# Six added pairs instead of four in the last head group of an attention block

**Trace summary.** How to read it: one execution, slowest core, us unless ns; L and a number is a source line. 1 busy time by engine, 2 the same in 40 slices (tenths; PEclk the granted TensorE clock), 3 DMA queues, 4 the chain that set the end, 5 groups by cost and what they waited for, 6 DMA issues and landing times.

```text
span 473.6 us, 6634 instructions; the slowest of 8 cores (472.3 to 473.6 us)
## 1 busy us (share of the span) xinstructions
PE 463.8 (98%) x2456; PEld 305.4 (64%) x2456; DVE 318.8 (67%) x541; ACT 216.5 (46%) x386; POOL 172.2 (36%) x150
## 2 busy tenths in 40 slices
PE   8899999999999999999999999999999999999997
PEld 8667887687778555544454445443434798888885
DVE  4745658778758888775787677753977876636453
ACT  1454313223221366664766466567885293413210
POOL 1100000000000089876888668889793100000000
PEclk9899999999999999999999999999999999999999
DMA  7947688976035477656568504546343990000002
GB/s 175 314 165 237 182 273 250 262 262 195 0 112 156 105 156 163 131 120 134 129 133 181 115 2 91 112 91 189 114 100 93 226 326 0 1 0 0 2 0 89
DMA packets 28183, 63.78 MB, mean 135 GB/s; under 512 B 3496, under 2 KB 3560, under 8 KB 26872
## 3 DMA queue, kind: packets, MB, share of 16 engines
q1 hardware_dynamic: 26712, 52.88, 40.0%
q0 software_dynamic: 1440, 10.49, 10.9%
HBM read 40.93 MB, written 11.03 MB: 110 GB/s over the span
## 4 chain that ended last, share of the span: by engine, by line
PE 89%; DVE 3%; ACT 3%; DMA 2%; issue 1%; SPq 0%; ACTq 0%
PE bank L662 20%; PE bank L620 13%; PE bank L773 12%; PE bank L764 12%; PE bank L922 9%; PE bank L936 9%; PE bank L789 4%; DMA x_in<-in_x 2%; PE bank L839 2%; DVE mpart L1195 2%; ACT prob L1065 2%; PE bank L584 2%; PE bank L603 2%; PE bank L723 1%; PE bank L595 1%
## 5 line engine op out<-in xcount | busy, mean ns | idle before, releaser
L1195 DVE TENSOR_REDUCE mpart<-bank 128x1 f32<-128x512 f32 x256 | 160.8, 684 | 59.6 <-PE bank L620 59.1
L377 POOL TENSOR_TENSOR pair<-prob 128x512 f32<-128x512 f32 x112 | 151.2, 1412 | 77.0 <-ACT prob L1065 69.7
L1065 ACT ACTIVATE prob<-bank 128x512 f32<-128x512 f32 x256 | 132.7, 614 | 66.4 <-PE bank L764 64.1
L620 PE MATMUL bank<-ks,qs 96*128 96x512 f32 x256 | 107.2, 427 | 1.6 <-DVE mpart L1195 0.9
L764 PE MATMUL bank<-qs,ks 97*128 97x512 f32 x256 | 92.4, 408 | 1.3 <-ACT prob L1065 1.1
L620 PEld LDWEIGHTS bank<-ks,qs 96*128 96x128 f32 x256 | 47.5, 188 | 49.8 <-DVE mpart L1195 27.2
L764 PEld LDWEIGHTS bank<-qs,ks 97*128 97x128 f32 x256 | 47.5, 189 | 24.8 <-ACT prob L1065 14.9
L773 PE MATMUL bank<-prob,vs 128*32 128x512 f32 x512 | 62.1, 598 | 0.0
L560 POOL TENSOR_TENSOR rstd<-var_eps,minus_half 128x1 f32<-128x1 f32 x20 | 12.3, 615 | 128.0 <-DVE var_eps L1144 128.0
L1041 ACT ACTIVATE st<-bank,qkv_b 128x512 fp32r<-128x512 f32 x20 | 13.6, 688 | 44.7 <-PE bank L662 42.7
L773 PEld LDWEIGHTS bank<-prob,vs 128*32 128x32 f32 x512 | 13.6, 109 | 29.0 <-ACT prob L1065 14.7
(11 more groups left out here) (144 smaller groups left out, 638.8 us busy)
## 6 DMA issues: line engine op xcount, KB each, us to landing
ks<-k_dram SPq DMA_DIRECT2D x45, 256.0 KB, 6.3
pair<-pair POOLq DMA_DIRECT2D x10, 1024.0 KB, 7.6
w_raw<-in_fc_w SPq DMA_DIRECT2D x8, 1024.0 KB, 13.4
k_dram<-st SPq DMA_DIRECT2D x15, 512.0 KB, 5.3
ada<-in_ada_w SPq DMA_DIRECT2D x6, 1024.0 KB, 13.2
x_in<-in_x SPq DMA_DIRECT2D x8, 512.0 KB, 11.8
qs<-q_dram SPq DMA_DIRECT2D x12, 256.0 KB, 7.9
q_dram<-st SPq DMA_DIRECT2D x4, 512.0 KB, 6.8
```

The lines of the kernel that those rows point to most:

```text
L377: engine.tensor_tensor(pair[pair_slot(s, p)][:, j, :], prob[2 * p % RING][:, j, :], prob[(2 * p + 1) % RING][:, j, :], ALU.add).then_inc(p ...
L620: nc.tensor.matmul(mx_ps[n % NBANK][:, :], qs[s % 3][0:STACK, j, q * P:(q + 1) * P], ks[s % 2][0:STACK, j, c * CH:(c + 1) * CH], start=Tru ...
L1065: nc.scalar.activation(prob[kt % RING][:, j, :], score_bank(HG * n + j)[:, :], ACT.Exp, scale=SCALE).then_inc(exp_done, 1)
L1195: nc.vector.tensor_reduce(mpart[:, jq, c:c + 1], mx_ps[n % NBANK][:, :], AX_X, ALU.max).then_inc(mx_free, 1)
```

**Timings so far.**

| what | value |
|---|---|
| time, median of 3 runs | 478.91 us (475.39 to 523.32) |
| the profiled execution | 475.67 us, of which the span of instructions is 473.6 us |
| busy in the span: TensorE, VectorE, ScalarE, GpSimd | 463.8, 318.8, 216.5, 172.2 us |
| busy from 317 to 366 us (49 us): TensorE, VectorE, ScalarE, GpSimd | 48.2, 33.1, 36.2, 37.2 us |
| additions by GpSimd, whole kernel | 112, mean 1412 ns |

**Computes.**

```python
ssg = silu(c) @ ada_w + ada_b
h = modulate(layernorm(x, ln1_w, ln1_b), msa_shift, msa_scale)
q, k, v = split(h @ qkv_w + qkv_b, 3)            # 16 heads of 32
scores = einsum('bhqd,bhkd->bhqk', q, k) / sqrt(32)
attn = softmax(scores, axis=-1)
a = einsum('bhqk,bhkd->bhqd', attn, v)
x = x + msa_gate * (a @ proj_w + proj_b)
h = modulate(layernorm(x, ln2_w, ln2_b), mlp_shift, mlp_scale)
x = x + mlp_gate * (gelu(h @ fc1_w + fc1_b) @ fc2_w + fc2_b)
```

**Patch.** GpSimd adds all of the pairs 0 to 5 in the last head group. Pair 0 is joined to pair 1 by the accumulating DMA (before, pair 0 to pair 2). The single sums of key tiles 2, 3, 6 and 7 go, and `pair` buffers are used in turn, so pairs 4 and 5 on GpSimd and 6 and 7 on VectorE wait for a buffer's earlier use.

```diff
--- before.py
+++ after.py
@@ -132,10 +132,9 @@
 
 HEADS = range(HG)
 
-LAST_PAIRS = (0, 2, 4, 5)
-
-FINAL_PAIRS = {6: 0, 7: 1}
-FIRST_DIRECT = 2
+LAST_PAIRS = (0, 1, 2, 3, 4, 5)
+
+FINAL_PAIRS = (6, 7)
 
 
 def paired(s, p):
@@ -156,9 +155,9 @@
 
 
 
-JOINED = ({0: 1, 2: 3, 4: 5}, {0: 1, 2: 3, 4: 5}, {0: 1, 2: 3, 4: 5}, {0: 2})
-
-SUMS_AT = ({1: 10, 3: 14, 6: 16, 5: 18, 7: 18}, {1: 10, 3: 14, 6: 16, 5: 18, 7: 18}, {1: 10, 3: 14, 6: 16, 5: 18, 7: 18}, {2: 14, 4: 12, 5: 16})
+JOINED = ({0: 1, 2: 3, 4: 5}, {0: 1, 2: 3, 4: 5}, {0: 1, 2: 3, 4: 5}, {0: 1})
+
+SUMS_AT = ({1: 10, 3: 14, 6: 16, 5: 18, 7: 18}, {1: 10, 3: 14, 6: 16, 5: 18, 7: 18}, {1: 10, 3: 14, 6: 16, 5: 18, 7: 18}, {1: 10, 2: 12, 3: 14, 4: 14, 5: 16})
 
 DEN_AT, RECIP_AT, NORM_AT = 3, 6, 10
 
@@ -170,9 +169,7 @@
 
 def pair_slot(s, p):
 
-    if s == LAST and p in FINAL_PAIRS:
-        return FINAL_PAIRS[p]
-    return p % 4 if s < LAST else LAST_PAIRS.index(p)
+    return p % 4
 
 
 def all_summed(s):
@@ -367,10 +364,11 @@
         def add_pair(engine, s, p, j):
 
             if j == 0:
-                n = pair_slot(s, p) if s == LAST else p
-                a, b = (s, n - 4) if n >= 4 else (s - 1, n + 4)
+                a, b = (s, p - 4) if p >= 4 else (s - 1, p + 4)
                 if a >= 0 and b in JOINED[a]:
                     engine.wait_ge(*joined(a, JOINED[a][b]))
+                elif a == LAST:
+                    engine.wait_ge(slot_summed, 1)
                 elif a >= 0:
                     engine.wait_ge(sums_done, sums_before(a) + list(SUMS_AT[a]).index(b) + 1)
             engine.wait_ge(exp_done, HG * (NKT * s + 2 * p + 1) + j + 1)
@@ -777,7 +775,7 @@
             def key_sums(s, p):
 
                 first, final = list(SUMS_AT[s])[0], list(SUMS_AT[s])[-1]
-                if s < LAST and p == first and s >= 1:
+                if p == first and s >= 1:
                     pe.wait_ge(den_copied, s)
                 if p in JOINED[s].values():
                     pe.wait_ge(*joined(s, p))
@@ -787,25 +785,15 @@
                     pe.wait_ge(*pair_added(s, p, HG - 1))
                 for j in range(HG):
                     last = nc.tensor.matmul(den_ps[j * HD:(j + 1) * HD, :], ones[:, :], pair[pair_slot(s, p)][:, j, :],
-                                            start=(s < LAST and p == first), stop=(p == (final if s < LAST else PAIRS - 1)))
+                                            start=(p == first), stop=(p == (final if s < LAST else PAIRS - 1)))
                 if s < LAST or p == PAIRS - 1:
                     last.then_inc(sums_done, 1)
-                elif p == 2:
+                else:
                     last.then_inc(slot_summed, 1)
 
-            def direct_sums(kt):
-
-                if kt == FIRST_DIRECT:
-                    pe.wait_ge(den_copied, LAST)
-                for j in range(HG):
-                    nc.tensor.matmul(den_ps[j * HD:(j + 1) * HD, :], ones[:, :], prob[kt % RING][:, j, :],
-                                    start=(kt == FIRST_DIRECT), stop=False)
-
             def values_last(kt):
 
                 pe.wait_ge(exp_done, HG * (NKT * LAST + kt + 1))
-                if not paired(LAST, kt // 2) and kt // 2 not in FINAL_PAIRS:
-                    direct_sums(kt)
                 values(LAST, kt)
 
             def step_sums(s, kt):
@@ -1362,10 +1350,8 @@
 
             def add_final(p, j):
 
-                if p == PAIRS - 2 and j == 0:
-                    dve.wait_ge(*joined(LAST, 2))
-                elif j == 0:
-                    dve.wait_ge(slot_summed, 1)
+                if j == 0:
+                    dve.wait_ge(slot_summed, p - 4)
                 dve.wait_ge(exp_done, HG * (NKT * LAST + 2 * p + 1) + j + 1)
                 nc.vector.tensor_tensor(pair[pair_slot(LAST, p)][:, j, :], prob[2 * p % RING][:, j, :], prob[(2 * p + 1) % RING][:, j, :],
                                         ALU.add).then_inc(final_pairs, 1)
```

**Forecast.** TensorE was taken to set the pace before the change, GpSimd after it: its last addition 8 to 9 us later, about 1.4 us coming back, net plus 7 us on 475.7 us; 483 us forecast, 477 to 491 us with 8 chances in 10.

**Effect.** Slower: a run takes 2.2% more time than it did.

The changed kernel takes 486.84 us (median of 4 runs, 485.78 to 509.81); the kernel before took 477.22 us (median of 4, 475.39 to 523.32). The ratio, from which executions with one disturbed die are left out, is 1.0222, 95% interval 1.019 to 1.0255: slower, by 10.6 us on the 475.7 us of the profiled execution before, and the interval leaves open whether by more than 2%. Later times are told as ratios to the kernel before too, since it ran again beside each of them, and differences between runs are worked out from these ratios.

What follows compares the result with a forecast made beforehand.

Steps and rivals of the forecast that it cites:

- The likelier of the stated outcomes: Whole kernel: a time within 2% of the kernel before, chance 0.68; slower by over 2% had 0.30, faster 0.02.
- GpSimd becomes the pace and delays the last sums by 7 us: Last head group: eight more GpSimd additions, 10 to 12 us, hold up the last exponentials and sums; net plus 7 us.
- GpSimd's last addition would end 8 to 9 us later: End of GpSimd's work in the last head group: its last addition, ending at 359.1 us before, moves by 8 to 9 us.
- the step that failed: Last head group: GpSimd's additions take 1.25 us alone, 2.47 us where VectorE prepares weights and 1.5 us later.
- The idle 3.29 us of GpSimd counted as room, worth perhaps half: Before 335.8 us: GpSimd's idle 3.29 us takes part of the added work, perhaps only half under VectorE's traffic.
- 1.4 us were to come back from a TensorE without backlog: End of the last head group: about 1.4 us comes back, as TensorE then has no backlog.
- The two sets of sums saved (1.7 us): TensorE in the last head group: four single sums go, two sums of pairs come, net two sets fewer, 1.7 us.
- The rival, that GpSimd hides most of the additions and the time is 475 us: Last head group: additions stretched by VectorE shrink elsewhere and hide behind saved sums, 475 us; no chance of its own given.

**Why the prediction came out as it did.**

**Main cause.** The change fills GpSimd in the stretch in which VectorE prepares the weights of the next stages, and the two engines exclude each other there. With that work of VectorE taken out of both kernels, six pairs instead of four cost 2.0 us (477.71 against 475.74 us); with it, 10.6 us. So 8.6 of the 10.6 us come only with that work. That the two engines exclude each other in it is read from the rows: GpSimd's first twelve additions took 1.88 us each beside it on core 0 and 1.25 us without it, memsets on VectorE or not, and VectorE's operations grew too.

**The number.** 483 us was forecast, 7 us more than before; measured were 486.84 us and, by the ratio 1.0222, 10.6 us more. That lies in the range of 477 to 491 us. The likelier of the stated outcomes was a change within 2%; the measured one lies on that border, interval 1.019 to 1.0255. The direction and the route were forecast; 2.4 of the 10.6 us came by a way that was not in the prediction, an engine shut out, so the number is nearer than the account behind it.

**GpSimd becomes the pace and delays the last sums by 7 us: nearly right where the engines took turns.** It was forecast that GpSimd's last addition would end 8 to 9 us later. On core 5 it ended at 366.3 us instead of 359.2 us, 7.1 us later, and the denominators were copied 7.6 us later; on core 7, the other with turns, 10.0 us later. The route was also as forecast, exponentials waiting for `prob` tiles that GpSimd still reads. The share was not even. Two pairs more are added, pair 1 and pair 3; with pair 3 given back to TensorE the kernel still took 7.0 us more than before (483.09 us), so what comes with pair 1 does two thirds of the damage. Of the 3.6 us given back, 2.4 us are about what shutting VectorE out had cost (see the step that failed), as without pair 3 it was shut out for four additions only. The additions of pair 1 stand right where the weights are prepared. Pair 0's join to pair 1 instead of pair 2 and the buffers used in turn came in the same change and were not measured apart from it; without VectorE's work all of it together cost 2.0 us. The twelve additions up to the join took 22.6 to 25.6 us, where twelve at 1.25 us would be 15 us.

**The idle 3.29 us of GpSimd counted as room, worth perhaps half: too kind.** On core 0 before the change, VectorE's `wp_lo` and `xres` operations took 2.29 us each and `bp_bc` 0.68 us, as each of them started while GpSimd was idle. After it they took 3.25, 3.25 and 1.78 us. GpSimd's gap had been the time in which VectorE worked undisturbed.

**The step that failed: VectorE was taken as the one that slows GpSimd, never as the one that is shut out.** On six of eight cores one VectorE operation was kept waiting for all of the sixteen additions that follow the join, the DMA by which GpSimd has pair 0 added to pair 1: 22.1 us for a subtraction that takes 2.3 to 3.3 us, or 20.6 us for a multiplication of 0.68 us. GpSimd then ran at 1.24 us per addition and ended only 3.8 us later than before (362.5 against 358.8 us on core 0). But VectorE's own additions of pairs 6 and 7 came at 368.8 us instead of 354.6 us, and the last sums waited for them. By the traces it cost time only on the four cores where the subtraction was caught: their denominators came 11.1 to 11.7 us later than before, against 7.6 to 10.0 us on the other four. With the join left out, VectorE was never shut out, and the kernel took 484.26 us, 2.4 us less by the ratios. That is two thirds of the gap between the forecast 7 us and the measured 10.6 us; what remains is 8.1 us, near the forecast 7 us.

**1.4 us were to come back from a TensorE without backlog: they did not.** On core 5 the denominators came 6.7 us after GpSimd's last addition, against 6.2 us before. On core 0 TensorE, having waited 4.7 us for VectorE, did its last sets of matmuls at 1.2 GHz, 1.71 to 1.93 us instead of 0.86 us: 5.35 us for three sets instead of 2.58 us, 2.8 us more.

**The two sets of sums saved (1.7 us)** bought nothing at the end: with the join left out TensorE made one of them again, and on core 5, where the engines took turns in both kernels, the denominators were copied at 372.9 us instead of 373.0 us.

**The rival, that GpSimd hides most of the additions and the time is 475 us,** is nearly what happened once VectorE's work on the weights is out: 477.71 us, and 476.88 us without the join as well, against 475.74 us for four pairs. It needed a condition that this kernel does not meet.

**What stays open:** which condition decides between taking turns and shutting VectorE out. It was seen only in runs of additions right behind the join; an operation of 0.7 to 2.6 us more ahead of it changed which operation was caught. The join alone is not enough: in the kernel before, eight additions follow it at once on every core, and VectorE was not shut out. Where the subtraction `w_lo` was well under way as the run began, the engines took turns. How the two are arbitrated was not measured.

**What to carry to other kernels.**

Count GpSimd and VectorE as one resource where VectorE's operations are of the kind that grew here: subtractions, multiplications and additions of two SBUF tiles (2.29 to 3.25 us, 0.68 to 1.78 us), and on core 5 the cast of 128x2048 (1.23 to 2.19 us). A gap of one may be the working time of the other. Before moving work to GpSimd, look at what stands behind VectorE's next operation in program order, as one blocked operation delays all of it; here the additions for which the last sums waited stood behind work that was not urgent. And compare the cores: three courses of the same program in one execution (the subtraction shut out, the multiplication shut out, turns) showed which of them cost time.

**What the runs showed of the hardware that was not expected.**

- A VectorE operation can be kept out for far longer than one GpSimd operation: 22.13 us over sixteen additions of 1.24 us. When GpSimd paused for 0.2 to 0.6 us, the blocked operation got through (8.4 us instead of 14.7 to 18.1 us, with VectorE's work on the weights left out).
- A run of 28 additions in 47.8 us did not do that where no DMA was issued by GpSimd within it: no VectorE operation beside it up to the pair additions took over 3.4 us, about 1 us more than alone. Nor did eight additions right behind a DMA issue in the kernel before.
- After 4.7 us of waiting in 11 us, TensorE's granted clock was 0.69 for the stretch on core 0, and 0.51 in its last 5 us. On core 1, with 9.10 of 11 us busy, it was 1.00, and there the denominators followed VectorE's last pair addition by 1.2 us, not 3.1 us.
